# Attention's end in a macaron block: bias added by POOL in steps 18 and 19, last two sums on VectorE, mean by query tile, output weights' low parts on POOL

**Trace summary.** How to read it: one execution, slowest core, us unless ns; L and a number is a source line. 1 busy time by engine, 2 the same in 40 slices (tenths; PEclk the granted TensorE clock), 3 DMA queues, 4 the chain that set the end, 5 groups by cost and what they waited for, 6 DMA issues and landing times.

```text
span 447.8 us, 7881 instructions; the slowest of 8 cores (436.9 to 447.8 us)
## 1 busy us (share of the span) xinstructions
PE 399.4 (89%) x2871; PEld 312.4 (70%) x2871; DVE 309.7 (69%) x713; ACT 225.5 (50%) x367; POOL 107.4 (24%) x123
## 2 busy tenths in 40 slices
PE   3879899999999899999998899997979975999994
PEld 3668798898897796687775656564545564786862
DVE  3785566665663668998745486798989885477646
ACT  1864364565553655246641646437368253474720
POOL 0031225235237020000010033243355312041100
PEclk9999999999999999999998899999999989799998
DMA  7947575786785442827304712122830454898221
GB/s 201 325 164 202 188 239 154 214 223 181 216 245 175 153 152 94 248 76 177 88 24 112 205 49 63 35 72 70 302 136 1 171 206 78 228 306 321 82 85 73
DMA packets 23026, 70.90 MB, mean 158 GB/s; under 512 B 4868, under 2 KB 7428, under 8 KB 20418
## 3 DMA queue, kind: packets, MB, share of 16 engines
q1 hardware_dynamic: 18770, 58.65, 42.8%
q0 software_dynamic: 4208, 11.65, 9.2%
HBM read 53.91 MB, written 9.44 MB: 141 GB/s over the span
## 4 chain that ended last, share of the span: by engine, by line
PE 66%; DVE 12%; DMA 11%; ACT 5%; issue 4%; POOL 0%; SPq 0%; DVEq 0%; POOLq 0%; ACTq 0%
PE ps L1898 30%; PE ps L2086 8%; DMA rows<-h_rows,token_row 8%; PE ps L2301 4%; PE ps L2273 4%; PE ps L2142 4%; PE ps L2016 3%; DVE block_max L1747 2%; PE ps L2313 2%; PE ps L2281 2%; PE ps L1909 2%; DMA pair<-y_rows 1%; PE ps L2378 1%; PE ps L2111 1%; PE ps L1915 1%
## 5 line engine op out<-in xcount | busy, mean ns | idle before, releaser
L1294 DVE TENSOR_TENSOR gu_lo<-gu_raw,gu_hi 128x704 fp32r<-128x704 f32 (+1 forms) x67 | 55.9, 862 | 30.2 <-ACT gu_hi L957 24.6
L836 POOL DMA_INDIRECT rows<-h_rows,token_row x31 | 33.6, 1083 | 91.4 <-DVE result_row L1446 55.9
L1747 DVE TENSOR_REDUCE block_max<-ps 128x4 f32<-128x512 f32 x64 | 42.2, 686 | 15.3 <-PE ps L2273 14.9
L957 ACT ACTIVATE gu_hi<-gu_raw 128x704 fp32r<-128x704 f32 (+1 forms) x68 | 49.6, 754 | 2.8 <-PE ps L1898 2.6
L1256 ACT ACTIVATE pair<-ps 128x1024 f32<-128x1024 f32 x32 | 32.7, 1022 | 21.2 <-PE ps L2313 20.9
L938 POOL TENSOR_TENSOR x_sb<-x_sb,block_weight 128x256 f32<-128x256 f32 x27 | 20.5, 759 | 76.5 <-DVE block_weight L1790 76.0
L846 POOL DMA_INDIRECT y_rows<-y_sb,result_row x20 | 21.2, 1058 | 70.3 <-ACT y_sb L1060 63.4
L2086 PE MATMUL ps<-dn_hi,actsT 128*128 128x512 f32 (+3 forms) x102 | 35.9, 409 | 0.1
L1898 PE MATMUL ps<-rowsT_hi,gu_hi 128*128 128x288 f32 (+1 forms) x192 | 34.5, 301 | 1.2 <-DVE rowsT_lo L1513 0.6
L1898 PE MATMUL ps<-rowsT_lo,gu_hi 128*128 128x288 f32 (+1 forms) x192 | 33.6, 295 | 0.6 <-issue 0.6
L1898 PE MATMUL ps<-rowsT_hi,gu_lo 128*128 128x288 f32 (+1 forms) x192 | 33.5, 295 | 0.1
(11 more groups left out here) (221 smaller groups left out, 893.6 us busy)
## 6 DMA issues: line engine op xcount, KB each, us to landing
gu_raw<-w_gu SPq DMA_DIRECT2D x14, 1408.0 KB
dn_raw<-w_dn SPq DMA_DIRECT2D x12, 768.0 KB
pair<-y_rows SPq DMA_DIRECT2D x10, 512.0 KB, 4.4
kst<-kT_hi SPq DMA_DIRECT2D x62, 64.0 KB, 2.0
gu_raw<-w_attn SPq DMA_DIRECT2D x3, 1024.0 KB
dn_more<-w_dn SPq DMA_DIRECT2D x4, 768.0 KB, 13.5
x_sb<-w_gu SPq DMA_DIRECT2D x2, 1408.0 KB
x_sb<-x SPq DMA_DIRECT2D x4, 512.0 KB, 8.1
```

The lines of the kernel that those rows point to most:

```text
L836: nc.gpsimd.indirect_dma_start(out=rows[0:rows_of_block, slot, :], out_offset=None, in_=h_rows, in_offset=bass.IndirectOffsetOnAxis(ap=tok ...
L957: nc.scalar.activation(gu_hi[:, j % 2, cols], gu_raw[place][:, cols], ACT.Copy).then_inc(gu_hi_done, 1)
L1294: v.tensor_tensor(gu_lo[:, j % 2, cols], gu_raw[raw_place(j)[0]][:, cols], gu_hi[:, j % 2, cols].bitcast(F32), ALU.subtract).then_inc(gu_l ...
L1747: v.tensor_reduce(block_max[:, q, half * HALF_BLOCKS:(half + 1) * HALF_BLOCKS, h], bank.rearrange("p (j k) -> p j k", k=P), AX.X, ALU.max) ...
```

**Starting point.**

| what | before |
|---|---|
| median of 3 runs | 448.36 us (448.26 to 450.21) |
| the profiled execution, its own time | 449.67 us |
| its span, slowest core (core 1) | 447.8 us |
| spans of the 8 cores | 436.9 to 447.8 us |
| PE busy | 399.4 us (89%), 2871 matmuls |
| DVE (VectorE) busy | 309.7 us (69%) |
| ACT (ScalarE) busy | 225.5 us (50%) |
| POOL (GpSimd) busy | 107.4 us (24%) |
| chain that ended last, share of the span | PE 66%, DVE 12%, DMA 11%, ACT 5%, issue 4% |
| mean granted TensorE clock by core | 0.974 to 0.981 |

**Computes.**

```python
def _flash_attention_v2(q, k, v, block_size, scale):     # 16 heads of 32, key blocks of 128
    ...
    def step(carry, kv):
        out, l, m = carry
        k_j, v_j = kv
        s = jnp.einsum('bhnqd,bhkd->bhnqk', qb, k_j) * scale
        m_ij = jnp.max(s, axis=-1, keepdims=True)
        p = jnp.exp(s - m_ij)
        l_ij = jnp.sum(p, axis=-1, keepdims=True)
        m_new = jnp.maximum(m, m_ij)
        alpha = jnp.exp(m - m_new)
        beta = jnp.exp(m_ij - m_new)
        l_new = alpha * l + beta * l_ij
        pv = jnp.einsum('bhnqk,bhkd->bhnqd', p, v_j)
        out_new = alpha * l / l_new * out + beta * l_ij / l_new * pv
        return ((out_new, l_new, m_new), None)
...
    return out @ w_out.T + b_out                         # _L0_attn_ref
...
    def step(acc, per_expert):                           # _L0_ffn_ref: 8 experts, top 2, H = 352
        gup, dp, cw = per_expert
        gate, up = jnp.split(h @ gup.T, 2, axis=-1)
        y = jax.nn.silu(gate) * up @ dp.T
        return (acc + cw[:, None].astype(acc.dtype) * y, None)
...
x = L0_attn_x                                            # (2, 1024, 512) float32
x = x + 0.5 * _L0_ffn_ref(_layernorm(x, axis=-1), ...)
x = x + _L0_attn_ref(_layernorm(x, axis=-1), L0_attn_w_qkv, L0_attn_w_out, L0_attn_b_out)
x = x + 0.5 * _L0_ffn_ref(_layernorm(x, axis=-1), ...)
```

**Patch.** Four things are changed around the end of attention. The output bias is loaded for all 128 partitions and added by POOL to x's two query tiles in steps 18 and 19, instead of by a product on TensorE. The low parts of the output weights are computed by POOL, in steps 20, 21, 23 and 24, instead of by VectorE in steps 25, 28, 29 and 30; ScalarE makes their high parts in the new steps too. The sums of the last two steps (30 and 31) are done by VectorE; in step 31 TensorE multiplies by ones first, into a bank of its own with a semaphore of its own. The last mean is made query tile by query tile, and TensorE goes through the output projection tile by tile, waiting for each tile's mean only ahead of group 3. The rest of the diff takes out code of no use and numbers semaphores anew, and is left out here.

```diff
--- before.py
+++ after.py
...
@@ -157,6 +156,9 @@
     BY_POOL = 0, HG - 1
     GU_PLACES = (0, 0, 1, THIRD, 0, 1, THIRD, 0)
     OWN = NE - 1
+    POOL_CHUNKS = {O_ITEM: GU_CHUNKS, GU_BASE[1] + 1: 1}
+    BY_DVE = 2
+    BIAS_STEPS = (2 * TT + 2, 2 * TT + 3)
     STEPS = GROUPS * TT
     Q_UNITS = GROUPS * QUERIES // BANK
     UNIT_GROUPS = BANK // QUERIES
...
@@ -199,7 +201,7 @@
     step_units[(GROUPS - 1) * TT] += beta_units(GROUPS - 1)[BETA_EARLY:]
 
     STEP_SPLITS = {step: (j, range(c, c + 1)) for j, some in ((GU_BASE[1], (TT // 2, TT - 1, TT + TT // 2, 2 * TT - 1)),
-                                                              (O_ITEM, (3 * TT + 1, 3 * TT + 4, 3 * TT + 5, 3 * TT + 6)))
+                                                              (O_ITEM, (2 * TT + 4, 2 * TT + 5, 3 * TT - 1, 3 * TT)))
                    for c, step in enumerate(some)}
 
 
...
@@ -372,7 +374,7 @@
         with ExitStack() as att:
             with ExitStack() as late:
                 sb(late, "below_bias", [P, 2 * KC * TOK - D])
-                bias = sb(late, "bias", [1, D])
+                bias = sb(late, "bias", [P, D])
             hT_hi = sb(att, "hT_hi", [P, KC, TOK], F32R)
             hT_lo = sb(att, "hT_lo", [P, KC, TOK], F32R)
             v_sb = sb(att, "v_sb", [P, TT, D])
...
@@ -452,18 +454,14 @@
         totals_added, terms_added = sem("totals_added"), sem("terms_added")
+        bias_added, last_ones = sem("bias_added"), sem("last_ones")
...
@@ -529,10 +527,12 @@
 
         def wait_gu_split(engine, j):
 
-            shared = int(j > GU_BASE[1])
-            engine.wait_ge(gu_lo_done, (splits_ahead(j) + 1) * GU_CHUNKS - shared)
-            if shared:
-                engine.wait_ge(gu_first_done, shared)
+            split = sorted(range(GU_ITEMS), key=splits_ahead)[0:splits_ahead(j) + 1]
+            by_pool = sum(POOL_CHUNKS.get(i, 0) for i in split)
+            if POOL_CHUNKS.get(j, 0) < GU_CHUNKS:
+                engine.wait_ge(gu_lo_done, len(split) * GU_CHUNKS - by_pool)
+            if by_pool:
+                engine.wait_ge(gu_by_pool, by_pool)
 
         def gu_item(b):
             return GU_BASE[b[0]] + b[1]
...
@@ -800,14 +800,14 @@
             for half in range(HALVES):
                 stack_keys(GROUPS - 1, half)
 
-            sp.dma_start(bias[:], b_out.unsqueeze(0)).then_inc(bias_in, 16)
+            sp.dma_start(bias[:], b_out.unsqueeze(0).to_broadcast([P, D])).then_inc(bias_in, 16)
             load_gu(O_ITEM)
             load_dn(DN_BASE[1])
             load_gu(GU_BASE[1] + 1)
             load_dn(DN_BASE[1] + 1)
             load_dn(DN_BASE[1] + 2)
             load_gu(GU_BASE[1] + 2)
-            sp.wait_ge(outT_ready, GROUPS)
+            sp.wait_ge(outT_ready, GROUPS - 1 + QT)
             load_gu(GU_BASE[1] + 3)
             sp.wait_ge(unit_full, NUMBER["O", QT - 1])
             load_dn(DN_BASE[1] + 3)
...
@@ -911,7 +911,7 @@
             def lower(j, all_cols, c, done):
 
                 cols = slice(c * all_cols // GU_CHUNKS, (c + 1) * all_cols // GU_CHUNKS)
-                pool.wait_ge(gu_hi_done, j * GU_CHUNKS + c + 1)
+                pool.wait_ge(gu_hi_done, splits_ahead(j) * GU_CHUNKS + c + 1)
                 nc.gpsimd.tensor_tensor(gu_lo[:, j % 2, cols], gu_raw[raw_place(j)[0]][:, cols],
                                         gu_hi[:, j % 2, cols].bitcast(F32), ALU.subtract).then_inc(done, 1)
 
...
@@ -926,8 +926,16 @@
 
             wait_drained(pool, ("K", 0, HALVES - 1))
             stack_head(nc.gpsimd, *BY_POOL, stack_by_pool, slice(BANK, TOK))
-            for step in range(STEPS - 1):
+            for step in range(STEPS - BY_DVE):
                 g, kt = divmod(step, TT)
+                if step in STEP_SPLITS and STEP_SPLITS[step][0] == O_ITEM:
+                    for c in STEP_SPLITS[step][1]:
+                        lower(O_ITEM, ATTN_COLS, c, gu_by_pool)
+                if step in BIAS_STEPS:
+
+                    t = BIAS_STEPS.index(step)
+                    pool.wait_ge(bias_in, 16)
+                    nc.gpsimd.tensor_tensor(x_sb[:, t, :], x_sb[:, t, :], bias[:], ALU.add).then_inc(bias_added, 1)
                 if kt:
 
                     done = g * (TT - 1) + kt - 1
...
@@ -940,7 +948,7 @@
                     pool.wait_ge(block_drained, step + 1)
                     nc.gpsimd.tensor_tensor(weighted[:, g % 2, :], weighted[:, g % 2, :], term[:, step % 2, :],
                                             ALU.add).then_inc(terms_added, 1)
-            lower(GU_BASE[1] + 1, GU_COLS, 0, gu_first_done)
+            lower(GU_BASE[1] + 1, GU_COLS, 0, gu_by_pool)
             rows_stored(1)
             run_blocks(pool, 1, begin, start(1), finish(1), sweep(1))
 
...
@@ -1799,16 +1801,30 @@
             def last_mean():
 
                 g, step = GROUPS - 1, STEPS - 1
-                dve.wait_ge(totals_added, GROUPS * (TT - 1) - 1)
                 total, mean = weight_total[:, g % 2, :], weighted[:, g % 2, :]
-                link(v.tensor_tensor(total, total, block_weight[:, step % 2, :], ALU.add))
-                dve.wait_ge(terms_added, GROUPS * (TT - 1) - 1)
-                dve.wait_ge(block_drained, step + 1)
-                v.tensor_tensor(mean, mean, term[:, step % 2, :], ALU.add)
-                link(v.reciprocal(inv[:], total))
-                link(v.tensor_tensor(mean, mean, inv[:], ALU.mult))
-                link(v.tensor_copy(outT_hi[:, g, :], mean))
-                v.tensor_tensor(outT_lo[:, g, :], mean, outT_hi[:, g, :].bitcast(F32), ALU.subtract).then_inc(outT_ready, 1)
+                bank, added = ps[:, OUT_BANK + step % 2, :], GROUPS * (TT - 1) - BY_DVE
+                dve.wait_ge(totals_added, added)
+                v.tensor_tensor(total, total, block_weight[:, (step - 1) % 2, :], ALU.add)
+                dve.wait_ge(terms_added, added)
+                dve.wait_ge(block_drained, step)
+                link(v.tensor_tensor(mean, mean, term[:, (step - 1) % 2, :], ALU.add))
+                dve.wait_ge(beta_copied, GROUPS * BETA_UNITS)
+                dve.wait_ge(last_ones, 1)
+                weight = block_weight[:, step % 2, :]
+                link(v.tensor_tensor(weight, ps[:, SCORE_BANK, 0:QUERIES], betaT[:, TT - 1, :], ALU.mult))
+                link(v.tensor_tensor(total, total, weight, ALU.add))
+                v.reciprocal(inv[:, 0:P], total[:, 0:P])
+                dve.wait_ge(probs_used, step + 1)
+                link(v.tensor_tensor(term[:, step % 2, :], bank[:, 0:QUERIES], weight, ALU.mult))
+                link(v.tensor_tensor(mean, mean, term[:, step % 2, :], ALU.add))
+                for q in range(QT):
+                    cols = slice(q * P, (q + 1) * P)
+                    if q:
+                        link(v.reciprocal(inv[:, cols], total[:, cols]))
+                    link(v.tensor_tensor(mean[:, cols], mean[:, cols], inv[:, cols], ALU.mult))
+                    link(v.tensor_copy(outT_hi[:, g, cols], mean[:, cols]))
+                    v.tensor_tensor(outT_lo[:, g, cols], mean[:, cols], outT_hi[:, g, cols].bitcast(F32), ALU.subtract
+                                    ).then_inc(outT_ready, 1)
 
             def output(g):
 
...
@@ -1858,10 +1874,10 @@
                 for u in step_units[step]:
                     if u not in first:
                         unit(u)
-                if step in STEP_SPLITS:
+                if step in STEP_SPLITS and STEP_SPLITS[step][0] != O_ITEM:
                     split_gu(*STEP_SPLITS[step])
-            weigh(STEPS - 1)
             last_mean()
+            dve.wait_ge(bias_added, QT)
             for q in range(QT):
                 dve.wait_ge(unit_full, NUMBER["O", q])
                 v.tensor_tensor(x_sb[:, q, :], unit_bank(("O", q)), x_sb[:, q, :], ALU.add).then_inc(unit_drained, 1)
...
@@ -2295,11 +2311,16 @@
 
                     pe.wait_ge(block_drained, step - 1)
                 bank = ps[:, OUT_BANK + step % 2, :]
-                for part, lhs in ((0, lambda h: v_sb[:, kt, (g * HG + h) * DH:(g * HG + h + 1) * DH]),
-                                  (1, lambda h: ones_f[:, 0:DH])):
+                parts = [(0, lambda h: v_sb[:, kt, (g * HG + h) * DH:(g * HG + h + 1) * DH]), (1, lambda h: ones_f[:, 0:DH])]
+                for part, lhs in parts if step + 1 < STEPS else parts[::-1]:
+                    to = bank[:, part * QUERIES:(part + 1) * QUERIES]
+                    if part and step + 1 == STEPS:
+                        to = ps[:, SCORE_BANK, 0:QUERIES]
                     for h in range(HG):
-                        mm = pe.matmul(bank[h * DH:(h + 1) * DH, part * QUERIES:(part + 1) * QUERIES], lhs(h),
-                                       probsT[:, step % 2, h, :], start=True, stop=True, tile_position=(0, h * DH))
+                        mm = pe.matmul(to[h * DH:(h + 1) * DH, :], lhs(h), probsT[:, step % 2, h, :], start=True, stop=True,
+                                       tile_position=(0, h * DH))
```

(37 more changed lines are left out.)

**Effect.** The edit cost 1.0% of the run time.

| what | before | after |
|---|---|---|
| median | 448.86 us (12 runs, 447.41 to 451.6) | 454.01 us (12 runs, 450.51 to 472.77) |
| ratio, 95% interval | | 1.010 (1.0069 to 1.0131): slower by 1% |
| profiled execution, its own time | 449.67 us | 455.1 us |
| span of the slowest core in it | 447.8 us (core 1) | 453.2 us (core 2) |
| POOL busy | 107.4 us | 116.0 us |

The 472.77 is a disturbed execution of a kind that both kernels show now and then; the ratios and mean spans in this document leave such executions out.

What follows compares the result with a forecast made beforehand. Two chains ending almost together, TensorE's products and VectorE's mean, bound the handover to the output projection. Of 2.1 us removed, 1.2 idles and some 0.7 is kept, giving 447.7 us, between 446.3 and 449.0.

Steps and rivals of the forecast that it cites:

- Where the last attend starts: End of attention: the last attend waits for the last exponential (345.88 + 1.03), so moving low parts shouldn't start it sooner.
- What leaves TensorE and what is kept of it: Output projection: bias products leave TensorE (2.1 us); some 0.7 is kept, the rest is spent waiting for the mean.
- the first tile's mean: Before group 3's products: tile 0 ready near 352.0 us, estimated from 347.7; TensorE idles 1.2 from 350.8.
- VectorE's first sum: End of attention: VectorE takes on POOL's last two sums, each 0.42 us.
- The price of the last 15 products: End of output projection: remaining 15 products take 3.7 us, 0.25 each, ending at 355.7 instead of 356.36; nothing downstream multiplies it.
- POOL's extra work in steps 18 to 24: Steps 18 to 24: POOL's bias sums and four low parts (at most 1.2 us each) hidden; totals needed two steps later.
- The rival for slower: Steps 18 to 24: POOL's extra 8 us delays VectorE's totals, attention loses some 2 us: 449.7 us; chance slower 0.08.

**Why the prediction was wrong.**

The prediction said 447.7 us, a small gain, with 0.79 for about the same time. The change made the kernel slower by 1.0% (0.7% to 1.3%), and two causes account for most of it. At the end, TensorE was left without work for 2.08 us and its clock then fell: the last 15 output products took 5.32 us in place of the 3.71 that 15 of them had taken, on six of eight cores. With eight small products put into that wait the 15 took 3.78 us, and the kernel went from 1.010 to 1.0013 times the time before. In step 21, POOL's low part of a weight chunk held up VectorE's work on the block maxima by 0.8 us. With that one chunk moved to step 25 the kernel went to 1.0039, and with both edits to 1.0001.

**Where the last attend starts.** The prediction held that taking low parts off VectorE would not start the last attend (TensorE's work of step 31) sooner, since it waits for the last exponential. The exponentials indeed came no sooner: from that of step 24 to that of step 31 every core takes 12.3 us, before and after. But before, the attend had waited for VectorE and not for the exponential. It started 0.27 us after the exponential's end, behind a sum that a low part had held back; after the change it started 0.06 us after it. With the low parts put back on VectorE and the rest of the change kept, the lag was 0.27 to 0.28 us again. These 0.2 us are the whole gain of the end, 11.0 us in place of 11.2 where the clock held.

**What leaves TensorE and what is kept of it.** The prediction took off two bias products (2.1 us), let TensorE idle 1.2 us for the first tile's mean, and kept 0.7 us. The wait was there but mis-sized, 2.08 us, and so nothing was kept: the last 15 products began 5.4 us after the last attend did, before and after. The first tile's mean came 5.4 us after the start of that attend (351.6 to 357.0 on core 2), not 4.8, and the nine products ahead of the wait were done 0.2 us sooner than priced. One of the terms of the mean is VectorE's first sum: priced at 0.42 us, it took 0.74 while POOL's last sum (352.09 to 352.82) was still under way. The kernel with the old end and the bias products, and only the low parts moved to POOL, shows the same from the other side: its end took 10.97 to 10.99 us, no longer than the new end at its best (11.01 to 11.04). So the new end by itself gained nothing.

**The price of the last 15 products.** This is the larger of the two steps that failed. The prediction priced the products at 0.25 us each from a stretch in which TensorE had not stopped, and said that nothing downstream would multiply the rest; it named the idle time itself but took idle time to cost only its length. Before, TensorE went from the bias products into the output products without a break and the granted clock was 1.00. After, on core 2, it did nothing for 2.08 us, the clock was still 0.97 in the first microsecond of work, and then 0.50, the 1.2 GHz level, for 3 us. A product took 0.63 us at the lower level and 0.40 at the full one. The Trainium skill, "TensorE: Matmul & The Clock Gate", section "What's actually happening", says that the throttled state is the default and that activity releases it; the trace agrees in that the clock was back at the full level before the last products, after TensorE had worked without a break. The same wait of 2.07 to 2.10 us was followed by a fall on six cores and by none on two (five and three with the chunk moved), so it is a risk and not a certainty. The removed bias products had done two jobs, and the second, to keep TensorE at work until the mean was there, stood in no row of the sum.

**POOL's extra work in steps 18 to 24.** This is the other step that failed. The prediction called the work hidden, because VectorE needs POOL's totals only two steps later. The totals were indeed never late: all idle time ahead of VectorE's weighing was ended by TensorE. The bias sums in steps 18 and 19 cost nothing either, with 70.8 to 70.9 us from step 1 to step 22 after and 70.8 before. But POOL's low part in step 21 overlapped an operation of VectorE that waits for nothing POOL makes. The operation reads two operands from SBUF; it took up to 0.99 us in place of 0.21 and ended right after POOL's instruction. TensorE waits for it, since it ends the search for the maxima, so the wait there went from 1.59 to 2.37 us. The Trainium skill, "SBUF — State Buffer", section "Who interferes with whom", has a rule for this: a VectorE instruction with two SBUF inputs and a GpSimd instruction that reads SBUF share a port, and the second blocks until the first is done. The trace agrees for this operation (1.11 us for two in place of 0.32). VectorE's reductions and products with an operand in PSUM, beside the same POOL operations, kept their 0.68 to 0.70 and 0.41 to 0.43 us. On five cores the clock fell after that wait too: the step from 23 to 24 took 5.08 us on four of them and 4.84 on one, and not 4.50.

**ScalarE's part, which the prediction left out.** The high parts moved with the low ones. In step 23 one of 0.62 us stands between a copy and the exponential of step 24, and that step became 0.41 us longer. POOL's low part of the same chunk can't be the cause, as it starts only after that exponential has (331.79 and 331.61 us on core 0). Putting high and low parts back into steps 25 to 30 took the stretch back to 4.09 us; moving the chunk of step 21 did not.

**The wide bias load, which the prediction left out too.** The bias now goes to 128 partitions, and its load stands right ahead of that of the output weights. ScalarE waited for these weights in step 20 on six cores of the changed kernel, 0.56 to 1.42 us. With the bias in one partition and the same high part in step 20, it waited on none. In the changed kernel's trace this delays no later exponential. Two other traced executions with the wide load have one core each on which the wait was 3.30 and 2.85 us, and these cores reached the exponential of step 23 0.4 us late. That the wide load is what makes the weights late is read from one traced execution of each kernel, and no run changes it alone.

**The rival for slower.** It named POOL as the cause and 449.7 us as the time, through late totals. POOL was part of the cause, through another mechanism; the fall of the clock was in neither case.

**What stays open.** In the profiled execution the three stretches add up to 2.5 us on the mean core (0.8 for step 22 to 23, 0.75 for step 23 to 24, 1.0 for the end), where the mean span (of the 8 cores, over the timed executions) rose by 3.4 us and the mean of the slowest cores' spans by 4.1. Filling the wait gave back 2.1 us of the mean span, more than the 1.2 (six eighths of 1.55) that the profiled execution has in it. More or longer falls of the clock in the other executions would fit both, but the clocks on record don't show them: the mean granted clock is 0.972 over the changed kernel's executions and 0.972 in the profiled one, and 0.978 in both for the kernel before. Where the difference comes from is not shown.

**What to carry to other kernels.**

Before work is taken off TensorE, see what it waits for next: if the next operand isn't ready sooner, the removed work turns into idle time, and idle time can cost more than its length, as the products behind it may then run at half the clock. Small products with an unread result, counted to end just before the operand comes, kept the clock here; too many delay the real ones (16 took 3.73 us for a wait of 2.1). When work is moved to POOL, check not only who waits for its results but what VectorE does at that moment with two operands in SBUF, and whether that lies on the chain.

**What was not expected of the hardware.**

- The same wait, 2.07 to 2.10 us, has different results on cores that run the same program at once: the clock fell after it on six cores, and on two it didn't. After the wait of 2.37 us for the maxima, the four products that follow took the full-clock 0.60 us on cores 0, 1 and 2 and up to 1.01 on the others. With both edits in place the clock fell on one core after waits of 0.40 and 1.43 us in a row, 1.1 us apart; the wait of 1.59 us in the kernel before was followed by no fall on any core.
- VectorE's operation on 32 elements per partition took 0.99 us beside a POOL instruction, and 0.19 to 0.21 without. How small an operation is says nothing about how long it can be held up: the hold-up is what is left of POOL's instruction.
- A small product of 128 x 128 float32 is recorded as two and took 0.23 us in a row of sixteen (3.73 us), half of which an estimate from the count of records had given.
